# Expert layers of a four-block transformer kernel: second half's routing in six units, its first picks and gathers inside units 6 and 7, and the 257th rows as two columns per expert

### What does this kernel compute?

```python
# x: 4 x 1024 x 128; 8 experts; hidden 512; capacity = 1024*2/8 + 1 = 257
scores = softmax(einsum('bsd,ed->bse', layernorm(x), router_w))
gate_vals, sel_idx = top_k(swapaxes(scores, 1, 2), 257)      # per batch and expert
tokens = xn[b_idx, sel_idx]
h = gelu(einsum('becd,edh->bech', tokens, w1) + b1)          # exact gelu
y = einsum('bech,ehd->becd', h, w2) + b2
out = zeros_like(x).at[b_idx, sel_idx].add(y * gate_vals[..., None])
x = x + out
```

### Which lines change?

It does four things in each expert layer. The routing of half 1, now of 29 steps, is placed by a table in units 0 to 5 (6, 5, 5, 5, 4 and 4 steps). The picks of units 8 and 9, their slot reading and their indices are made in units 6 and 7, and their gathers are issued after the additions of units 6 and 7, instead of both after those of unit 7. For half 0, the first pick is made ahead of the router's last two steps, and the second one after the indices of the first unit. The 257th rows are gathered as 16 rows, and each expert computes two columns (one for each batch) in place of 128; VectorE's sum after each unit is gone, and the columns of all experts are copied, turned once and multiplied by the threshold when the half ends.

The diff, with unchanged lines cut out:

```diff
@@ -1176,7 +1176,7 @@
-            STEPS = 28
+            STEPS = 29
@@ -1194,12 +1194,13 @@
                 self.slot, self.gate, self.gres = buf(f"slot{h}", [P, P]), buf(f"gate{h}", [P, P]), buf(f"gres{h}", [P, NC, R])
-                self.last_tok, self.own_gate = buf(f"last_tok{h}", [P, 1], U32), buf(f"own_gate{h}", [P, NE])
+                self.last_tok = buf(f"last_tok{h}", [R, 1], U32)
                 self.ch, self.var, self.std = sem("chain"), sem("ln_var"), sem("ln_std")
...
                 self.last_sum, self.last_at = sem("last_sum"), sem("last_at")
+                self.known = sem("gates_known")
                 self.logits = bank[1][:, 0:P].rearrange("p (c b e) -> p c b e", c=NC, b=2)
@@ -1314,21 +1315,21 @@
                 yield
-                e.wait_ge(self.g, PRIME + 2)
-                then(e.tensor_tensor(self.both[:, :], self.last_one[:, :], token_of[:, :], ALU.mult))
-                e.tensor_reduce(tail[:, 5:6], self.both[:, :], AX.X, ALU.add).then_inc(self.last_sum, 1)
                 rows = slice(h * R, (h + 1) * R)
                 e.wait_ge(self.gt, PRIME + 1)
-                mark(e.tensor_scalar(slot_of[:, :, rows], side[:, 0:P].rearrange("p (c r) -> p c r", c=NC), -1.0, None, ALU.add))
+                e.wait_ge(self.g, PRIME + 2)
+                then(e.tensor_scalar(slot_of[:, :, rows], side[:, 0:P].rearrange("p (c r) -> p c r", c=NC), -1.0, None, ALU.add))
+                yield
                 gates = side[:, P:2 * P].rearrange("p (c r) -> p c r", c=NC)
...
                 then(e.tensor_copy(facts[:, :, rows, 3], self.gres[:, :, :]))
-                mark(e.tensor_tensor(facts[:, :, rows, 4], self.gres[:, :, :], facts[:, :, rows, 3], ALU.subtract))
-                mark(e.tensor_scalar(self.own_gate[:, :], own[:, :], threshold, None, ALU.mult))
+                e.tensor_tensor(facts[:, :, rows, 4], self.gres[:, :, :], facts[:, :, rows, 3], ALU.subtract).then_inc(self.known, 1)
+                then(e.tensor_tensor(self.both[:, :], self.last_one[:, :], token_of[:, :], ALU.mult))
+                e.tensor_reduce(tail[:, 5:6], self.both[:, :], AX.X, ALU.add).then_inc(self.last_sum, 1)
                 yield
                 e.wait_ge(self.tot, PRIME + NDIGIT + 2)
-                e.tensor_copy(self.last_tok[:, :], totals[:, 8:9]).then_inc(self.last_at, 1)
+                e.tensor_copy(self.last_tok[:, :], totals[0:R, 8:9]).then_inc(self.last_at, 1)
                 yield
@@ -1408,8 +1410,8 @@
             hT = buf("hT", [P, KH, HALF])
-            xl, xlT, yl_sum = ([buf(f"{n}{h}", [P, D]) for h in two] for n in ("xl", "xlT", "yl_sum"))
-            hl = buf("hl", [P, KH, P])
+            xl, xlT = [buf(f"xl{h}", [R, D]) for h in two], [buf(f"xlT{h}", [P, 2, NE]) for h in two]
+            hl, ylT = buf("hl", [P, KH, 2]), [buf(f"ylT{h}", [P, NC, 2, NE]) for h in two]
             yl_blk = [buf(f"yl_blk{h}", [P, 4, D]) for h in two]
@@ -1417,14 +1419,16 @@
             s_tr, s_xev, s_h, s_a = sem("turned"), sem("turned_ev"), sem("hidden"), sem("gelu")
-            s_y, s_yev, s_yl, s_ylev = sem("expert_out"), sem("gated"), sem("last_out"), sem("last_kept")
-            s_lt, s_ltev, s_blk = sem("last_turned"), sem("last_ev"), sem("last_blocks")
+            s_y, s_yev, s_yl = sem("expert_out"), sem("gated"), sem("last_out")
+            s_lt, s_ltev, s_ylT, s_ylr, s_blk = (sem(n) for n in ("last_turned", "last_ev", "last_kept", "last_by_row", "last_blocks"))
             s_fin, s_add = sem("bias"), sem("bias_added")
...
             facts_ps = misc[:, 0:NMH * 8].rearrange("p (m f) -> p m f", f=8)
-            y_ps, yl_ps = bank[2], bank[3][:, 0:P]
+            y_ps = bank[2]
+            ylT_ps = bank[3][:, 0:2 * NE].rearrange("p (e b) -> p e b", b=2)
+            yl_ps = bank[3][:, P:2 * P]
             tile_bank = (wide[0][:, 0:HALF], wide[0][:, HALF:2 * HALF])
@@ -1434,9 +1438,12 @@
-            def advance(steps, n):
-
-                if n < NE - 1:
+            per_slot = {0: (2, 1, 2, 1), 1: (2, 1, 1, 1), 2: (1, 1, 2, 1), 3: (1, 1, 2, 1), 4: (1, 1, 1, 1), 5: (1, 1, 1, 1)}
+            assert sum(sum(n) for n in per_slot.values()) == Router.STEPS
+
+            def advance(steps, n, slot):
+
+                for _ in range(per_slot[n][slot] if n in per_slot else 0):
                     next(steps)
@@ -1496,18 +1503,19 @@
                     for n in range(UNITS):
-                        if n + 2 < UNITS and (n + 2) % NE >= 2:
+                        if n + 2 < UNITS and n + 2 != NE and n + 2 != NE + 1:
                             gather(n + 2)
                         scatter(n)
-                        if n + 1 == NE:
-                            gather(NE)
-                            gather(NE + 1)
+                        if n + 2 == NE or n + 2 == NE + 1:
+                            gather(n + 2)
...
                         e.wait_ge(s_pick, PRIME + n + 1)
+                        if ex == 0:
+                            e.wait_ge(half[h].known, PRIME + 1)
                         e.wait_ge(s_f, PRIME + n)
@@ -1518,8 +1526,13 @@
                         e.wait_ge(s_gl[h], 16)
-                        e.wait_ge(s_ylev, PRIME + h * NE)
-                        e.transpose(yl_ps, xl[h][:, :], ident[:, :]).then_inc(s_lt, 1)
+                        e.wait_ge(s_xev, PRIME + h * NE)
+                        e.transpose(bank[0][:, 0:R], xl[h][:, :], ident[0:R, 0:R]).then_inc(s_lt, 1)
+                        e.wait_ge(s_ltev, PRIME + h + 1)
+
+                    def turn_out(h):
+                        e.wait_ge(s_ylT, PRIME + h + 1)
+                        e.transpose(yl_ps, ylT[h].rearrange("p c b e -> p (c b e)"), ident[:, :]).then_inc(s_ylr, 1)
@@ -1543,9 +1556,6 @@
                         h, ex = divmod(n, NE)
-                        if n == NE:
-                            read_slots(NE)
-                            read_slots(NE + 1)
                         if ex == 0:
@@ -1553,9 +1563,9 @@
                         ins.then_inc(s_tr, 1)
-                        if n + 2 < UNITS and (n + 2) % NE >= 2:
+                        if n + 2 < UNITS and n + 2 != NE:
                             read_slots(n + 2)
-                        advance(other, n)
+                        advance(other, n, 0)
                         if n == 0:
@@ -1563,12 +1573,13 @@
                                      start=True, stop=True).then_inc(s_h, 1)
-                        advance(other, n)
-                        e.wait_ge(s_ltev, PRIME + h + 1)
+                        advance(other, n, 1)
+                        if n + 2 == NE:
+                            read_slots(NE)
                         tile_free(n * TILES + KH)
                         for k in range(KH):
-                            ins = e.matmul(tile_bank[(n * TILES + KH) % 2][:, k * P:(k + 1) * P], w1b[:, ex, k * P:(k + 1) * P],
-                                           xlT[h][:, :], start=True, stop=True)
+                            ins = e.matmul(tile_bank[(n * TILES + KH) % 2][:, 2 * k:2 * k + 2], w1b[:, ex, k * P:(k + 1) * P],
+                                           xlT[h][:, :, ex], start=True, stop=True)
                         ins.then_inc(s_h, 1)
@@ -1577,17 +1588,18 @@
                             if m == 1:
-                                advance(other, n)
+                                advance(other, n, 2)
                         ins.then_inc(s_y, 1)
                         e.wait_ge(s_a, PRIME + n * TILES + KH + 1)
-                        e.wait_ge(s_ylev, PRIME + n)
+                        if n == NE:
+                            e.wait_ge(s_blk, PRIME + 1)
                         for k in range(KH):
-                            ins = e.matmul(yl_ps, hl[:, k, :], w2b[:, ex, k, :], start=(k == 0), stop=(k == KH - 1))
+                            ins = e.matmul(ylT_ps[:, ex, :], w2b[:, ex, k, :], hl[:, k, :], start=(k == 0), stop=(k == KH - 1))
                         ins.then_inc(s_yl, 1)
-                        advance(other, n)
+                        advance(other, n, 3)
+                        if ex == NE - 1:
+                            turn_out(h)
                         if 11 <= n < 15:
-                            if n == 11:
-                                e.wait_ge(s_blk, PRIME + 1)
                             finish(0, n - 11)
@@ -1603,27 +1615,27 @@
                             e.wait_ge(s_lt, PRIME + h + 1)
-                            e.activation(xlT[h][:, :], yl_ps, ACT.Copy).then_inc(s_ltev, 1)
+                            e.activation(xlT[h].rearrange("p b e -> p (b e)"), bank[0][:, 0:R], ACT.Copy).then_inc(s_ltev, 1)
                         e.wait_ge(s_tr, PRIME + n + 1)
...
                         e.activation(xgT[n % 2][:, :], bank[0][:, :], ACT.Copy).then_inc(s_xev, 1)
-                        advance(other, n)
+                        advance(other, n, 0)
                         for k in range(KH):
...
```

(52 more changed lines are left out.)

### What did one profiled run look like?

One profiled execution on the slowest core, in us unless ns is written; L12 is line 12 of the kernel. 1 busy time (PEld: TensorE's weight loads), 2 busy tenths in 40 slices (PEclk: granted clock), 3 DMA queues, 4 the chain that ended last, 5 costly groups with the idle time before them and its releaser, 6 DMA issues. The chain is left out here.

```text
span 2114.5 us, 41760 instructions
## 1 busy us (share of the span) xinstructions
PE 1800.6 (85%) x15505; PEld 958.4 (45%) x15505; DVE 1423.1 (67%) x3187; ACT 1185.2 (56%) x2376; POOL 538.2 (25%) x766
## 2 busy tenths in 40 slices
PE   3789999999999836979667999999999999259797
PEld 1345666666665524657531222222222222247576
DVE  4566666666666067843359999999999993677441
ACT  1316666666666413323154888888888888124241
POOL 1021212122221204768640000000000000037684
PEclk9759999999999857989787999999999999569897
DMA  3763662644440042333230000000000000413334
GB/s 102 213 123 65 109 120 40 129 82 81 86 89 2 2 139 47 41 54 42 41 138 28 17 30 18 17 21 28 17 17 27 22 2 2 139 43 41 56 42 84
DMA packets 101368, 126.73 MB, mean 60 GB/s; under 512 B 14152, under 2 KB 60400, under 8 KB 101168
## 3 DMA queue, kind: packets, MB, share of 16 engines
q1 hardware_dynamic: 76976, 106.48, 21.0%
q0 software_dynamic: 24192, 17.61, 6.3%
HBM read 87.45 MB, written 35.65 MB: 58 GB/s over the span
## 5 line engine op out<-in xcount | busy, mean ns | idle before, releaser
L1012 DVE TENSOR_REDUCE mx<-wide 128x2 f32<-128x1024 f32 x512 | 603.4, 1220 | 51.3 <-PE wide L944 38.8
L1040 ACT ACTIVATE pT<-bank 128x512 f32<-128x512 f32 x1024 | 555.3, 595 | 84.6 <-PE bank L937 77.6
L761 ACT ACTIVATE pT<-bank 128x512 f32<-128x512 f32 (+3 forms) x768 | 350.1, 490 | 240.2 <-PE bank L631 217.7
L937 PE MATMUL bank<-q_st,k_st 51*128 51x512 bf16 x1024 | 354.5, 386 | 22.2 <-ACT pT L1040 5.5
L944 PE MATMUL wide<-k_st,q_st 48*128 48x512 bf16 x1024 | 351.1, 398 | 23.4 <-DVE mx L1012 12.9
L730 DVE TENSOR_REDUCE mx<-wide 128x1 f32<-128x640 f32 (+3 forms) x256 | 257.9, 1021 | 120.4 <-PE wide L641 115.7
L953 PE MATMUL bank<-pT,vst 128*32 128x256 f32 x4096 | 327.9, 392 | 0.1
L641 PE MATMUL wide<-k_st,q_st 120*128 120x512 f32 (+3 forms) x768 | 310.4, 416 | 2.6 <-DVE mx L730 1.0
L631 PE MATMUL bank<-q_st,k_st 122*128 122x512 f32 (+3 forms) x768 | 299.7, 394 | 7.0 <-ACT pT L761 4.9
L937 PEld LDWEIGHTS bank<-q_st,k_st 51*128 51x128 bf16 x1024 | 91.4, 93 | 316.1 <-ACT pT L1040 273.3
L1492 POOL DMA_INDIRECT acc_rows<-yg,idx x128 | 202.3, 1581 | 88.8 <-DVE yg L1697 54.1
(11 more groups left out here) (251 smaller groups left out, 2049.1 us busy)
## 6 DMA issues: line engine op xcount, KB each, us to landing
q_st<-rope_split SPq DMA_DIRECT2D x72, 256.0 KB
k_st<-rope_split SPq DMA_DIRECT2D x72, 256.0 KB
qk_split<-parts SPq DMA_DIRECT2D x8, 1024.0 KB, 7.6
q_st<-qk_split SPq DMA_DIRECT2D x96, 64.0 KB
k_st<-qk_split SPq DMA_DIRECT2D x96, 64.0 KB
qk_parts<-parts SPq DMA_DIRECT2D x8, 768.0 KB, 4.7
w1b<-in_L_ffn_w SPq DMA_DIRECT2D x2, 2048.0 KB, 10.0
acc_rows<-x_sb SPq DMA_DIRECT2D x4, 1024.0 KB, 13.8
```

The lines of the kernel that those rows point to most:

```text
L761: e.activation(pT[:, u % NPB, q0:HALF], bank[u % 2][:, q0:HALF], ACT.Exp, scale=scale).then_inc(s_p, 1)
L937: e.matmul(bank[u % 2][:, :], k_st[at][64 * r:64 * r + KROW, jj, kc * P:(kc + 1) * P], q_st[at][64 * r:64 * r + KROW, jj, J * HALF:(J + 1) ...
L1012: e.tensor_reduce(mx[G % 2][:, kh, pair:GH:2, c], wide[w % 2][:, :].rearrange("p (r k) -> p r k", r=2), AX.X, ALU.max).then_inc(s_sf, 1)
L1040: e.activation(pT[:, u % NPB, :], bank[u % 2][:, :], ACT.Exp, scale=scale).then_inc(s_p, 1)
```

### What were the times without the change?

| | before |
|---|---|
| median of 3 runs | 2114.41 us (2111.88 to 2116.96) |
| profiled execution, its own time | 2116.31 us |
| its span | 2114.5 us |
| PE, TensorE matmul | 1800.6 us, 85% |
| DVE, VectorE | 1423.1 us, 67% |
| ACT, ScalarE | 1185.2 us, 56% |
| POOL, GpSimd | 538.2 us, 25% |
| mean granted TensorE clock | 0.912 |

### What was predicted before the run?

Each expert layer bound by TensorE and VectorE up to unit 7, a gap between halves, then TensorE; 10 + 1 + 1 - 1 = 11 us a layer, 22 in two, takes 2114.4 to 2092 us (2078 to 2104).

### Did it help?

| | median | range | runs |
|---|---|---|---|
| before | 2114.14 us | 2111.88 to 2120.82 | 10 |
| after | 2125.12 us | 2122.71 to 2126.97 | 10 |

A forecast was written before the change was run, and what follows sets the result against it.

The forecast's parts named there:

- The gap: Between the halves: unit 9 would begin near 1996.8 us rather than 2006.73, 10 us gained a layer.
- The main term of that sum: Behind unit 6's additions: GpSimd spends 5.10 us on four gathers and 7.60 on four additions, 12.70 a unit.
- The narrow rows: In each layer's units: narrower 257th rows and their dropped sums would gain 1 us a layer.
- The routing in six units: In units 1 to 3: a search step added to them, partly won back in units 4 to 6, 1 us a layer lost.
- The layer's start: At the start of each expert layer: 1 us gained.
- The way to end slower that I named: TensorE and VectorE wait for each other, units 0 to 3 each grow 5 us, GpSimd's queue keeps the gap's gain: 2132 us.

### Why was the prediction wrong?

I forecast 2092 us, and the kernel went from 2114 to 2125. The main cause: the change closed the gap between the halves as forecast and saved 22 us in the two layers, but it narrowed the 257th rows' products from 128 moving columns to 2, with which TensorE's clock was granted lower in units 12 to 15, and it put routing steps at places where TensorE waits for them. With the products padded back to 128 columns the kernel took 2114.1 us, 11 us less. With only the steps of units 3 and 5 moved it took 2115.9, 9 us less. With both, and the first picks in their old order, it took 2098.8 us. The routing in six units costs 5.5 us more by itself, most of it at the start of the layers. In the profiled executions the losses add up to 29.3 us against the 22 gained.

- **The gap, "10 us gained" a layer: right.** From unit 7's start to unit 9's it went from 39.2 and 39.4 us to 28.6 and 28.8, 10.6 less in each layer. The main term of that sum, GpSimd's 12.70 us for four gathers and four additions, held: in the second layer it took 13.7 us from unit 6's first addition to unit 7's, with 1.2 us for the gather of the 257th rows among them.
- **The narrow rows, counted with their dropped sums as "1 us a layer" gained: this step failed in sign.** On the kernel before, they alone made it 0.32% slower (0.20 to 0.44%), 7 us. The matmuls got hardly shorter, 283 to 252 ns each, with the same eight weight loads in each product: in units 9 to 11, where the clock stayed at 1.00, that and the rest of the change saved 0.3 us of 34.1. What TensorE's clock does when its matmuls carry fewer columns stood in no term of the sum. In units 12 to 15 the granted clock went from 0.97 and 0.93 to 0.84 and 0.84, that is from 3 and 7 us to 17 us a layer at the 1.2 GHz level, while TensorE counted as busy 97% of the time in both kernels. The first products of units 12 and 13 took 5.21 and 6.53 us for 8 matmuls, and both took 3.85 before. Padding alone brought the clock back to 0.93 and units 12 to 15 from 109.1 to 102.6 us. The Trainium skill, TensorE: Matmul & The Clock Gate, "What's actually happening", says that the clock is set by "how busy the PE has been recently". The trace agrees only if busy isn't read as the profile's busy share: that stayed at 97% and the clock fell.
- **The routing in six units, "1 us a layer lost": this step failed in size.** Counted from the moment half 0's slots are known, unit 7 starts 10.0 and 11.6 us later in the changed kernel. The sum had an added step in units 1 to 3 and none in unit 0, which got six steps for four; and it priced steps by their own length, not by where they stand in TensorE's order. The packing of 28 steps, with the old products, cost 0.26% (5.5 us), of which 4.9 us fell ahead of unit 1. A fifth step in unit 3, and the slots turned ahead of unit 5's first product, where TensorE waited 1.66 us for VectorE, cost 9 to 10 us in the two layers; moving both gave that back, with as many steps in six units. Part of it is waiting and part the clock behind it: unit 5 of the second layer went from 14.2 to 13.2 us with the steps moved, and to 11.8 with the products padded as well, when its clock rose from 0.87 to 1.00.
- **The layer's start, "1 us" gained: wrong.** It took 63.4 us in the two layers and takes 71.2, 7.8 more, of which 4.9 came with the packing alone. The new order of the first picks gave nothing: with the old order the time was 2125.4 us. Nor was the early square root of unit 0 the trouble: taken behind the gelus, it made the kernel 12.5 us slower.
- **The way to end slower that I named**, packed steps that make the first units wait and a GpSimd queue that keeps the gap's gain, had its first half right in kind, at 10.0 and 11.6 us a layer in place of 20. The queue had no part: the stretch between units 7 and 9 kept its 10.6 us a layer, and units 8 to 11 took 47 us a layer in the kernel before, in the changed one and in the one with padding, moved steps and old order, where 16 us stayed won.

What stays open: padding and moved steps, worth 11 and 9 to 10 us alone, would leave about 2104 us, and the kernel with both and the old order took 2099. That the clock in unit 5 came back only with both fits this, but the old order was in the same run, so the last 5 us weren't split. Of the 7.8 us at the layers' start, 2.9 have no shown cause, and single executions of nearly the same program differ there by some 3 us. Why the narrow products lowered the clock in units 12 to 15 and not in units 9 to 11 isn't shown either.

### What carries over to other kernels?

Narrowing a matmul whose weight load stays may save next to nothing (here 283 to 252 ns), and it can cost the clock of everything around it: compare the granted clock of the stretch, not TensorE's busy share, before and after. When steps of a side task are spread over a pipeline, price each by what an in-order engine has behind it at that point; put a step that waits for another engine behind a long product, not ahead of it. A closed gap shows in full in its own stretch: if the total moves little, take the stretches one by one against before.

### What did the runs show that I had not expected?

Repeating 2 columns 64 times, work whose results nobody reads, made the kernel 0.54% faster (ratios 1.0046 and 0.9992). In units 12 to 15, with TensorE 97% busy, the granted clock was 0.84 with 2 moving columns in 16 of each unit's matmuls and 0.93 with 128. In units 9 to 11 it was 1.00 with either.
